# Latent attention: the score matmuls of four heads in PE's four groups of 32 rows, with one shared key operand

## The edit

The score matmuls of the latent attention read only the 32 rows of their head, from `qM` and from one key operand `kM` of 128 x 512, in which the four groups of 32 rows hold the same keys. Each carries the position of its row group (32 g, 0) in the array. The four partial copies into `kM` become one of 128 partitions, and the memset of `kM` goes. The other two attentions pass the rows that they used, as slices; `None` for `tile_position` leaves the position to the default.

```diff
-        self.kM = a(32384, 4 * S // 2).bitcast(BF16).rearrange("p (g s) -> p g s", g=GRP)
+        self.kM = a(32384, S // 2).bitcast(BF16)
...
-    def __init__(self, sem, i, causal, scale, vdim, q, k, v, probs, o, ost, kv_heads=H, rows=(96, 98)):
+    def __init__(self, sem, i, causal, scale, vdim, q, k, v, probs, o, ost, kv_heads=H, rows=(slice(0, 96), slice(0, 98))):
...
-        self.rows = rows
+        self.fixed_rows = rows
         self.rope = kv_heads == H
+    def rows(self, g):
+        return self.fixed_rows or 2 * (slice(32 * g, 32 * g + 32),)
+    def array(self, g):
+        return None if self.fixed_rows else (32 * g, 0)
...
-            mm = pe.matmul(m.bank[:, u % 2, at], a.q(GRP * hg + g)[0:a.rows[0]][:, qt * P:(qt + 1) * P],
-                           a.k(GRP * hg + g)[0:a.rows[0]][:, 0:tile.width], start=True, stop=not a.causal)
+            mm = pe.matmul(m.bank[:, u % 2, at], a.q(GRP * hg + g)[a.rows(g)[0]][:, qt * P:(qt + 1) * P],
+                           a.k(GRP * hg + g)[a.rows(g)[0]][:, 0:tile.width], start=True, stop=not a.causal,
+                           tile_position=a.array(g))
...
-            mm = pe.matmul(m.bank[:, 2 + i % 3, at], a.k(GRP * hg + g)[0:a.rows[1]][:, kt * P:(kt + 1) * P],
-                           a.q(GRP * hg + g)[0:a.rows[1]][:, lo:S], start=True, stop=not a.causal)
+            mm = pe.matmul(m.bank[:, 2 + i % 3, at], a.k(GRP * hg + g)[a.rows(g)[1]][:, kt * P:(kt + 1) * P],
+                           a.q(GRP * hg + g)[a.rows(g)[1]][:, lo:S], start=True, stop=not a.causal,
+                           tile_position=a.array(g))
...
-            for g in range(GRP):
-                dve.tensor_copy(m.kM[32 * g:32 * g + 32, g, :], m.bankb[32 * g:32 * g + 32, 1, 0:S])\
-                   .then_inc(s.klat_placed, 1)
+            dve.tensor_copy(m.kM, m.bankb[:, 1, 0:S]).then_inc(s.klat_placed, 1)
...
-    pool.memset(m.kM, 0.0).then_inc(a.consts, 1)
...
-                         lambda h: m.qM[:, h // GRP, :], lambda h: m.kM[:, h % GRP, :],
-                         lambda h, kt: m.vM[:, kt, :], m.probsM, m.oM, m.ostM, rows=(P, P))
+                         lambda h: m.qM[:, h // GRP, :], lambda h: m.kM,
+                         lambda h, kt: m.vM[:, kt, :], m.probsM, m.oM, m.ostM, rows=None)
```

More of the change, by code:

```diff
@@ L927, in latent_tensor @@
     pe.wait_ge(s.klat_stacked, 10)
-    pe.wait_ge(a.consts, 5)
+    pe.wait_ge(a.consts, 4)
     for t in range(NT):
@@ L961, in latent_vector @@
                         m.kp[:, part].unsqueeze(2).to_broadcast([P, NT, 4, LAT])).then_inc(s.klat_stacked, 1)
-    dve.wait_ge(a.consts, 5)
+    dve.wait_ge(a.consts, 4)
     dve.tensor_copy(m.vM[:, :, 0:LAT], ckv).then_inc(s.vlat_made, 1)
@@ L1790, in latent_ready @@
                 pe.wait_ge(attM.placed_dve, NT)
-                pe.wait_ge(s.klat_placed, GRP)
+                pe.wait_ge(s.klat_placed, 1)
                 pe.wait_ge(s.vlat_made, 1)
```

## The program it belongs to

```python
C_q = x @ Wq_d + bq_d                       # 12 numbers a position
C_kv = x @ Wkv_d + bkv_d                    # 4 numbers a position
q = (C_q @ W_qk + b_qk).reshape(b, s, 32, 4)
scores = jnp.einsum('bqhd,bkd->bhqk', q, C_kv) / jnp.sqrt(4)
attn = jax.nn.softmax(scores, axis=-1)      # over 512 keys, no mask
V = (C_kv @ Wv_u + bv_u).reshape(b, s, 32, 16)
out = jnp.einsum('bhqk,bkhd->bqhd', attn, V).reshape(b, s, 512)
out = out @ Wo + bo
```

## Where the time went without the edit

| | us |
|---|---|
| median of 3 runs | 4322.2 (4319.91 to 4327.3) |
| the profiled execution | 4311.01 |
| its span | 4309.3 |
| PE, DVE, ACT, POOL busy in the span | 3415.0, 2574.1, 1684.6, 1054.7 |
| share of the chain that ended last: PE, DVE, ACT | 56%, 24%, 7% |
| mean granted clock of PE | 0.884 |
| first pass: latent scores alone | 372 to 394 |
| first pass: scores, shifted scores and values | 396 to 480 |
| first pass: shifted scores and values | 480 to 498 |
| first pass: line 979, four copies of 32 x 512 into `kM` | 1.77 |
| first pass: line 1012, memset of `kM` on POOL | 1.81 |

### One profiled run, no edit

The page is one execution under the profiler, slowest core; times in us unless marked ns, Lnnn a source line. Parts: engine busy times, 40 slices in busy tenths (PEclk is TensorE's granted clock), DMA queues, the critical chain, the costliest instruction groups (busy, mean ns, idle before and its releaser), DMA issues.

```text
span 4309.3 us, 42802 instructions
## 1 busy us (share of the span) xinstructions
PE 3415.0 (79%) x15532; PEld 1540.8 (36%) x15576; DVE 2574.1 (60%) x3753; ACT 1684.6 (39%) x2807; POOL 1054.7 (24%) x793
## 2 busy tenths in 40 slices
PE   1897896778978967789789677897887769696978
PEld 0443232234422322344223223442332234343434
DVE  7546559935464599363645993636459936364544
ACT  0443544314435443144354431443544315342533
POOL 5000008820000088100000881000008810101000
PEclk6997988988979889889798898897988988887979
DMA  3010001020100010201000102010001020101010
GB/s 115 1 63 1 1 6 40 34 69 1 63 1 1 6 52 22 69 1 63 1 1 10 52 18 69 1 63 1 1 15 52 13 54 2 25 2 25 2 25 11
DMA packets 121658, 113.28 MB, mean 26 GB/s; under 512 B 80252, under 2 KB 85096, under 8 KB 121320
## 3 DMA queue, kind: packets, MB, share of 16 engines
q1 hardware_dynamic: 121448, 110.45, 8.1%
HBM read 98.89 MB, written 10.75 MB: 25 GB/s over the span
## 4 chain that ended last, share of the span: by engine, by line
PE 56%; DVE 24%; issue 7%; ACT 7%; DMA 2%; POOL 2%; another core or an unknown queue 1%; SPq 1%; DVEq 0%; ACTq 0%; POOLq 0%
DVE banks L1376 7%; PE banks L494 7%; PE banks L538 6%; DVE row_max L586 5%; PE banks L521 5%; PE banks L716 4%; PE banks L1074 4%; PE banks L1222 4%; PE banks L1160 3%; PE banks L352 3%; PE banks L1118 3%; PE banks L896 3%; DVE arena L1385 2%; PE banks L697 2%; PE banks L1064 2%
## 5 line engine op out<-in xcount | busy, mean ns | idle before, releaser
L586 DVE TENSOR_REDUCE row_max<-banks 128x1 f32<-128x512 f32 (+3 forms) x1216 | 761.2, 658 | 249.5 <-PE banks L497 156.1
L651 ACT ACTIVATE arena<-banks 128x512 f32<-128x512 f32 (+1 forms) x1216 | 658.5, 578 | 566.0 <-PE banks L524 356.6
L1222 PE MATMUL banks<-arena,ident 128*128 128x512 f32 x1024 | 537.5, 665 | 196.5 <-POOL arena L1302 122.0
L339 POOL TENSOR_SCALAR ln_rstd<-ln_mean_var 128x1 f32<-128x1 f32 x144 | 33.1, 230 | 2669.7 <-DVE ln_mean_var L325 2669.7
L494 PE MATMUL banks<-arena 128*128 128x512 bf16 (+4 forms) x1500 | 520.4, 372 | 64.1 <-DVE row_max L586 32.8
L1287 ACT ACTIVATE banks<-arena,A 128x511 f32<-128x511 f32 x512 | 331.7, 681 | 438.4 <-DVE banks L1376 296.3
L1316 POOL TENSOR_TENSOR arena<-arena 128x1024 f32<-128x1024 f32 x172 | 403.9, 2357 | 383.6 <-DMA arena<-state_rows 288.3
L521 PE MATMUL banks<-arena 128*128 128x512 bf16 (+4 forms) x1528 | 462.5, 333 | 18.6 <-ACT arena L651 12.3
L1222 PEld LDWEIGHTS banks<-arena,ident 128*128 128x128 f32 x1024 | 205.4, 210 | 519.3 <-issue 208.1
L352 PE MATMUL banks<-ident,xn 128*128 128x128 f32 x576 | 134.4, 416 | 305.3 <-DVE xn L331 268.2
L360 ACT ACTIVATE xT<-banks 128x512 f32<-128x512 f32 x144 | 85.5, 598 | 666.3 <-PE banks L352 666.2
(11 more groups left out here) (173 smaller groups left out, 4835.3 us busy)
## 6 DMA issues: line engine op xcount, KB each, us to landing
arena<-state_rows SPq DMA_DIRECT2D x64, 512.0 KB, 5.6
arena<-in_W_inT SPq DMA_DIRECT2D x8, 2048.0 KB, 11.7
arena<-in_W_outT SPq DMA_DIRECT2D x4, 2048.0 KB, 11.3
x_res<-in_x SPq DMA_DIRECT2D x4, 1024.0 KB, 5.6
arena<-in_wq SPq DMA_DIRECT2D x4, 1024.0 KB, 8.8
arena<-in_wk SPq DMA_DIRECT2D x4, 1024.0 KB, 10.5
arena<-in_wv SPq DMA_DIRECT2D x4, 1024.0 KB, 12.3
arena<-in_wo SPq DMA_DIRECT2D x4, 1024.0 KB, 14.3
```

Source lines behind the costliest of these rows:

```text
L586: dve.tensor_reduce(m.mx[:, hg % 2, v:v + tile.heads], m.bank[:, u % 2, tile.all()].rearrange("p (g n) -> p g n", g=tile.heads), AX.X, ALU ...
L651: act.activation(a.probs[:, i % SLOTS, tile.all()], m.bank[:, 2 + i % 3, tile.all()], ACT.Exp, scale=a.scale).then_inc(a.exped, 1)
L1222: mm = pe.matmul(m.bank[:, 6, :], m.ident[:, :], m.prod(u)[:, x, :], start=False, stop=(k == 3 and x == 1))
```

## Measured

Slower: a run takes 3.4% more time than it did.

The kernel takes 4464.06 us in the median of four runs (4438.92 to 4496.04), before 4321.85 (4319.91 to 4327.3): the ratio is 1.0335 (95% interval 1.0276 to 1.0395). The runs after spread over 57 us, those before over 7. The profiled execution after is the one of 4438.92 us; it had the highest mean granted clock of the four runs, 0.837 (4496.04 us: 0.824).

A forecast was written before the change was run, and what follows sets the result against it. VectorE's maxima bound the scores alone, then PE is busy 77.39 of 84 us; at clock 0.50 the stage loses 60 us a pass (4,560 us), or 46 with overlap (4,505). Predicted 4,530 us, between 4,410 and 4,600, 0.82 for slower.

The forecast's parts named there:

- That little could be won at the full clock: Joint stretch of scores, shifted scores and values: score matmuls still stream 512 columns, so the change removes little there.
- The setup: Key operand setup: four copies of 1.77 us become one, at most 1.3 us a pass, likelier 0.6; 2 to 5 in all.
- The overlap: Latent stage: only a shifted score and the next score could overlap; a group then takes some 4.9 us, the kernel 4,505.
- The clock's fall: Latent stage: clock stays at 0.50 instead of 1.00, as in the scan's 32-row matmuls; 46 to 60 us a pass lost.
- the case without overlap: Latent stage at clock 0.50, nothing overlapping: a group takes 5.4 us, 60 us a pass lost, 240 in four, kernel 4,560.
- The strongest way to the other side: Latent stage: values alone or busy time lift the clock to 1.00, groups keep 3.36 us, only copies count: 4,318 us.

## Afterwards

### Why the forecast held, and where its size was off

**The cause.** The kernel became 142 us slower (4321.85 to 4464.06 us) because PE's granted clock fell in the latent stages: in the 84 us from 396 to 480 of the first pass it was 1.00 before and 0.54 after, with PE busy 77.4 and 77.3 us. What lowers it is the number of rows that the score matmuls take. With 128 rows, 96 of them zeros, the stretch of scores, shifted scores and values had a mean clock of 0.99; with 64 rows, half of them zeros, 0.93, and the kernel took 4338.24 us; with 32 rows 0.60 to 0.74, and 4464.06 us. The useful products are the same in all three. With only the first scores (those for the row maxima) on 32 rows it was 0.88, though the switches of height that come with this cost time too (4388.11 us in all). It is neither the overlap nor idle time: with every head in row group 0, so that each first head was computed four times, nothing overlapped, PE was busy 158.18 of 159.20 us, and the clock was 0.52 and the kernel slowest, at 4550.72 us. Nor is it the explicit position or the switch of height at the values, which the kernel with 64 rows has too.

The Trainium skill, "TensorE: Matmul & The Clock Gate", Part 1 (What's actually happening), has the gate follow how busy PE has been. The run with every head in row group 0 differs from it, and the measurement decides: PE was busy almost without a gap, in score matmuls of 32 rows and the values, and the clock stayed at a mean of 0.52.

**That little could be won at the full clock: right.** The forecast said that VectorE paces the stage and that a score mostly waits for it. Where the clock was at 1.00 after the change a group (four scores, four shifted scores and their values) took 3.30 us, before 3.31; VectorE's four maxima took 2.48 us both times, and it waited 0.81 and 0.82 us for the next score, which stands behind the values on PE. The Trainium skill, "TensorEngine Tiling (Array Packing)", Performance Considerations (PSUM Bottleneck), says that tiling speeds up PE but not the emptying of PSUM. The two times of a group agree with it: pairs of scores ran at once in 0.39 us, and VectorE, which reads them from PSUM, took as long as before.

**The setup: right.** One copy for four. From the start of the key copy to VectorE's first row maximum the first pass took 13.62 us (360.11 to 373.73), before 14.22 (360.16 to 374.38): 0.60 us a pass, 2.4 us in four. The forecast held 0.6 a pass for likelier and 2 to 5 us in all.

**The overlap: near in size, wrong in form.** The forecast allowed only a shifted score and the next score to overlap, and took a group at 4.9 us with that and 5.4 without. It took 4.81; with every head in row group 0, where nothing overlaps, 5.39. But the trace shows pairs of scores that start together (two at 406.45 us, then two shifted scores at 406.85), so the score issued third ran beside the first, ahead of the shifted score issued between them. Only the second half of a group has the overlap of the forecast (a shifted score at 408.24, the next score at 408.43), so that the 4.9 came out so near is in part luck.

**The clock's fall: right. Its extent: mis-sized.** The forecast read it from the scan, a later layer of the kernel before, where 32-row matmuls kept PE busy 8.77 of 8.80 us at 0.50. It held the clock at 0.50 for all of the stage from the first shifted score on, the last seven groups without scores included: with overlap 46 us a pass, 184 in four. In the trace after, which is of the fastest of the four runs, the four latent stages lost 32.0, 18.4, 36.8 and 36.8 us, 124.0 together. The clock came back to 1.00 in spells, and in the first pass for all of its end: 0.98 from 504 to 536 us. That, and the weight given to the case without overlap (4,560 us), which did not occur, put 4,530 us 66 us too high; the range held the measured time. The strongest way to the other side, that the values or busy time alone hold the clock, did not come about.

**What stays open.** Adding a 128-row matmul ahead of each shifted score of the changed kernel brought the clock back to a mean of 0.86, but the kernel took 4464.88 us, no less: the added work and its switches of height (a group took 3.88 us even at 1.00, and 6.71 at 0.50) cost as much as the clock gave. A changed kernel with 32 rows that keeps the full clock all along was not run; what it would take is known only from the stretches at 1.00.

### What to carry to other kernels

Before cutting a matmul to fewer rows, look at what paces the stage and at the clock in a stretch where the kernel already runs such matmuls: zero rows cost no time in the matmul itself (with 128 rows, 96 of them zeros, and with 32, score and shifted score started 0.22 us apart at clock 1.00), and here they kept PE at 2.4 GHz. One key operand for four saved 0.60 us of setup a pass; the 32 rows that come with it cost 142 us. The scores on 64 rows, with the setup as before, cost 18 us (4338.24 beside 4320.13). Where other engines pace the stage, as here VectorE at 3.3 us a group, packed row groups have nothing to give.

### What the runs showed of the hardware that was not expected

Changing the height of the matmuls costs time. Matmuls of 512 columns and one height started 0.22 us apart at clock 1.00 and 0.43 at 0.50; with 32 and 128 rows in turn they started 0.32 and 0.54 apart, which made a group with only the first scores on 32 rows 3.55 us at 1.00 instead of 3.3: eight such steps and 1.00 us of values. The Trainium skill, "TensorEngine Tiling (Array Packing)", Tiling Modes (Key Properties), says that a change of tiling mode drains PE; the 0.10 us more at 1.00 and 0.11 at 0.50 agree.

The clock did not come back for busy time alone. In the second pass after the change it rose within 1.4 us behind the values (from 1310.14 us) and four 128-row transposes (from 1312.01 to 1313.1), and then held for some 17 us of the usual groups. In the first three passes each rise of the latent stage came at the end of such a block of values and transposes or within 1 us behind it, but not every block brought one: in the first pass it rose behind the transposes of 421.34, 462.20 and 503.05 us, and not behind those of 441.01 and 481.87. Why those brought none is open.

A clock that comes and goes like this goes with a wide spread of the runs: 57 us over four, with the mean clock falling from 0.837 to 0.824 as the time rose from 4438.92 to 4496.04 us, where the kernel before had 7 us.
